# Gated cross-attention and experts on one core: the last two pairs' softmax sums by products with ones, and three weight remainders on GpSimd

**Trace summary.** The page is one execution under the profiler, slowest core; times in us unless marked ns, Lnnn a source line. Parts: engine busy times, 40 slices in busy tenths (PEclk is TensorE's granted clock), DMA queues, the critical chain, the costliest instruction groups (busy, mean ns, idle before and its releaser), DMA issues.

```text
span 714.1 us, 14356 instructions
## 1 busy us (share of the span) xinstructions
PE 654.0 (92%) x5392; PEld 491.8 (69%) x5392; DVE 526.4 (74%) x1074; ACT 374.0 (52%) x581; POOL 354.2 (50%) x450
## 2 busy tenths in 40 slices
PE   5779999999989889899999999999999999779994
PEld 4656666666778777676777767777677776557884
DVE  5767887776598887798677777778889778746533
ACT  3656776665543444554464455545554446416652
POOL 3294444450034422566667566765666566680131
PEclk9779999999999999999999999999999999999997
DMA  8200000000300003000001000002000002010211
GB/s 187 25 0 2 2 2 3 2 2 1 120 3 1 0 1 111 2 1 1 2 1 31 16 2 16 17 14 61 1 3 1 1 2 60 21 51 12 67 49 56
DMA packets 35268, 16.97 MB, mean 24 GB/s; under 512 B 12824, under 2 KB 33648, under 8 KB 35072
## 3 DMA queue, kind: packets, MB, share of 16 engines
q1 hardware_dynamic: 33680, 14.94, 8.0%
q0 software_dynamic: 512, 1.05, 0.5%
q10 hardware_dynamic: 1008, 0.07, 0.1%
HBM read 12.05 MB, written 3.93 MB: 22 GB/s over the span
## 4 chain that ended last, share of the span: by engine, by line
PE 67%; DVE 20%; issue 6%; POOL 2%; ACT 1%; DMA 1%; SPq 0%; POOLq 0%; DVEq 0%; ACTq 0%
PE ps L1938 64%; DVE o L1638 3%; DVE pmax L1625 2%; PE ps L1949 2%; DVE mx L1308 2%; DVE kql L1613 1%; DVE exm L1504 1%; DVE pmax L1622 1%; POOL y_tok L726 1%; POOL xs_scratch L718 1%; PE ps L2042 1%; DMA raw<-in_L_xattn_Wproj_dram 1%; PE ps L2587 1%; DVE wsel L1501 0%; DVE rt_y L1415 0%
## 5 line engine op out<-in xcount | busy, mean ns | idle before, releaser
L1015 ACT ACTIVATE p<-ps 128x1024 f32<-128x1024 f32 x96 | 96.5, 1025 | 151.2 <-PE ps L1938 151.2
L752 POOL TENSOR_TENSOR acc<-p 128x256 f32<-128x256 f32 x128 | 94.9, 773 | 74.3 <-ACT p L1015 74.2
L1938 PE MATMUL ps<-p,v 128*64 128x256 f32 (+1 forms) x1280 | 123.4, 384 | 0.8 <-DVE xr L1334 0.6
L1938 PE MATMUL ps<-kqh 64*128 64x256 f32 (+1 forms) x640 | 111.3, 374 | 13.6 <-DVE pmax L1622 4.0
L758 POOL TENSOR_TENSOR acc<-acc,p 128x256 f32<-128x256 f32 x128 | 91.8, 749 | 54.2 <-ACT p L1015 54.1
L1622 DVE TENSOR_REDUCE pmax<-ps 128x2 f32<-128x1024 f32 x64 | 78.2, 1222 | 33.5 <-PE ps L1938 33.4
L1308 DVE TENSOR_REDUCE mx<-ps 128x1 bf16<-128x512 f32 x128 | 82.5, 687 | 26.6 <-PE ps L1938 26.0
L1938 PEld LDWEIGHTS ps<-p,v 128*64 128x64 f32 (+1 forms) x1280 | 66.1, 126 | 46.8 <-issue 15.3
L1938 PEld LDWEIGHTS ps<-kqh 64*128 64x128 f32 x640 | 62.6, 193 | 43.1 <-issue 34.4
L655 POOL TENSOR_SCALAR q<-qst,rmask 128x256 fp32r<-128x256 f32 x64 | 58.8, 939 | 59.2 <-ACT qst L775 59.2
L879 ACT ACTIVATE p<-ps 128x1024 f32<-128x1024 f32 x64 | 65.5, 1025 | 23.1 <-PE ps L1938 21.5
(11 more groups left out here) (318 smaller groups left out, 1431.5 us busy)
## 6 DMA issues: line engine op xcount, KB each, us to landing
w_raw<-in_L_ffn_W_dram SPq DMA_DIRECT2D x8, 256.0 KB, 2.7
ys_scratch<-y SPq DMA_DIRECT2D x22, 64.0 KB, 1.5
ctx_all<-in_ctx_dram SPq DMA_DIRECT2D x4, 256.0 KB, 5.6
raw_kv<-in_L_xattn_Wkv_dram SPq DMA_DIRECT2D x1, 1024.0 KB, 4.9
ctx_all<-in_L_ffn_W_dram SPq DMA_DIRECT2D x4, 256.0 KB, 3.6
w_raw_late<-in_L_ffn_W_dram SPq DMA_DIRECT2D x4, 256.0 KB, 3.8
xs_scratch<-xnA SPq DMA_DIRECT2D x1, 832.0 KB, 4.5
xs_rawA<-xs_scratch SPq DMA_DIRECT2D x3, 256.0 KB, 3.2
```

Source lines behind the costliest of these rows:

```text
L752: ins = pool.tensor_tensor(acc1[:, at], p1[:, s, 0, at], p1[:, s, 1, at], ALU.add)
L1015: act.activation(p1[:, g % 2, u, :], bank(2 * (n % 2), 2), ACT.Exp, scale=SCALE1).then_inc(a_exp1.sem, 1)
L1938: return pe.matmul(o, lhsT, rhs, start=start, stop=stop)
```

**Old kernel.**

| | us |
|---|---|
| time, median of 3 runs | 718.05 (717.65 to 720.27) |
| time of the profiled execution | 715.89 |
| its span | 714.1 |
| TensorE busy | 654.0 (92%) |
| VectorE busy | 526.4 (74%) |
| ScalarE busy | 374.0 (52%) |
| GpSimd busy | 354.2 (50%) |
| chain that ended last: TensorE / VectorE / GpSimd | 67% / 20% / 2% |

**Computes.**

```python
x = x + tanh(g_xattn[0]) * L0_xattn(layernorm(x), ctx)      # 16 heads of 8
x = x + tanh(g_ffn[0])   * L0_ffn(layernorm(x))             # 8 LoRA experts, top 2
x = x + tanh(g_xattn[1]) * L1_xattn(ctx, layernorm(x))      # 16 heads of 64
x = x + tanh(g_ffn[1])   * L1_ffn(layernorm(x))             # 8 experts, top 1

# L1_xattn: 4 batches, 256 queries, 512 + 256 keys
dots = einsum('bhid,bhjd->bhij', q, k) * scale
out = einsum('bhij,bhjd->bhid', softmax(dots, axis=-1), v)  # then @ Wout
# L1_ffn: every token through its one expert
h = gelu(x @ W1[e] + b1[e])                                 # 128 -> 512
y = h @ W2[e] + b2[e]                                       # 512 -> 128
```

**Patch.** For the last two pairs (UNFOLDED = 30) GpSimd makes no additions; TensorE multiplies all six blocks of p with ones, accumulating in PSUM. The last three experts' W2 remainders are made on GpSimd after the scatters, in two instructions each, instead of on VectorE after the last pair. On TensorE the sums of pair 31 stand right behind its values, and the first group of slots is turned ahead of the output products. The waits of the first Gelu, the first hidden remainder and the first down product follow.

```diff
@@ -282,6 +282,8 @@
         TURN_SLOTS = (1, 5, 9, 11, 14, 18)
         EXP_SLOT = 4
         RANK_AT = (bank(7)[:, NQ:NQ + (TOKEN_TILES[0] + 1) * E], bank(7)[:, 0:(TOKEN_TILES[1] + 1) * E])
+        UNFOLDED = G1 - 2
+        LOW_ON_POOL = 3
         onecol = ident[:, MAXROW:MAXROW + 1]
         TURN_BANK = [4] + [7] * (B - 1)
         ROUTE_BANK = [5] + [7] * (B - 1)
@@ -744,6 +746,8 @@
                 s = g % 2
                 if g == G1 - 2:
                     scattered(0, xnA, range(TOKEN_TILES[0]))
+                if g >= UNFOLDED:
+                    continue
                 pool.wait_ge(a_exp1.sem, a_exp1.after(g, 2))
                 if g >= 1:
                     pool.wait_ge(g_fold.sem, g)
@@ -763,6 +767,12 @@
                 a = acc1[:, :].rearrange("p (j n q) -> p j n q", j=2, n=2)
                 pool.tensor_tensor(fold1[:, s, :, :], a[:, :, 0, :], a[:, :, 1, :], ALU.add).then_inc(g_fold.sem, 1)
 
+            for e in range(E - LOW_ON_POOL, E):
+                pool.wait_ge(a_ffnH.sem, E + e + 1)
+                for c in range(FC // 2):
+                    ins = pool.tensor_tensor(w2_hl[:, e, 2 * c:2 * c + 2, 1, :], w2_raw(e)[:, 2 * c:2 * c + 2, :],
+                                             w2_hl[:, e, 2 * c:2 * c + 2, 0, :], ALU.subtract)
+                ins.then_inc(g_wlow.sem, 1)
             spread_hot(0)
             scattered(1, xnB3, range(TOKEN_TILES[1]))
             spread_hot(1)
@@ -1114,7 +1124,7 @@
             def gelu(tile):
                 act.wait_ge(e_up.sem, tile + 1)
                 if tile == 0:
-                    act.wait_ge(g_acc.sem, g_acc.after(G1, 0))
+                    act.wait_ge(g_acc.sem, g_acc.after(UNFOLDED, 0))
                 if tile >= 2:
                     act.wait_ge(e_hidT.sem, tile - 1)
                 act.activation(hid1[:, tile % 2, :], bank(UP_BANK[tile % 2]), ACT.Gelu).then_inc(a_gelu.sem, 1)
@@ -1766,7 +1776,7 @@
             def hidden_low(tile):
                 dve.wait_ge(a_hidH.sem, tile + 1)
                 if tile == 0:
-                    dve.wait_ge(g_acc.sem, g_acc.after(G1, 0))
+                    dve.wait_ge(g_acc.sem, g_acc.after(UNFOLDED, 0))
                 if tile >= 2:
                     dve.wait_ge(e_down.sem, tile - 1)
                 dve.tensor_tensor(hidT_l[:, tile % 2, :], bank(HID_BANK[tile % 2]), hidT_h[:, tile % 2, :],
@@ -1894,7 +1904,7 @@
                 if g in W2_PAIRS:
                     w2_low(W2_PAIRS.index(g))
                 if g == G1 - 1:
-                    for e in range(2, E):
+                    for e in range(2, E - LOW_ON_POOL):
                         w2_low(e)
             slots_low(0)
             divide1(G1 - 1)
@@ -2448,9 +2458,16 @@
                 ins.then_inc(e_pv1.sem, 1)
 
             def sums1(g):
-                pe.wait_ge(g_fold.sem, g + 1)
-                for j in range(2):
-                    ins = mm(bank(6)[j * D1:(j + 1) * D1, NQ:2 * NQ], onesf[:, :], fold1[:, g % 2, j, :])
+                o = [bank(6)[j * D1:(j + 1) * D1, NQ:2 * NQ] for j in range(2)]
+                if g >= UNFOLDED:
+                    for k in range(TK):
+                        for j in range(2):
+                            ins = mm(o[j], onesf[:, :], p1[:, g % 2, k // 2, j * BANK + (k % 2) * NQ:j * BANK + (k % 2 + 1) * NQ],
+                                     k == 0, k == TK - 1)
+                else:
+                    pe.wait_ge(g_fold.sem, g + 1)
+                    for j in range(2):
+                        ins = mm(o[j], onesf[:, :], fold1[:, g % 2, j, :])
                 ins.then_inc(e_den1.sem, 1)
 
             def outputs1(b):
@@ -2590,7 +2607,8 @@
             def down1(tile):
                 pe.wait_ge(d_hidL.sem, tile + 1)
                 if tile == 0:
-                    pe.wait_ge(d_ffnL.sem, 2 * E)
+                    pe.wait_ge(d_ffnL.sem, 2 * E - LOW_ON_POOL)
+                    pe.wait_ge(g_wlow.sem, 4 + LOW_ON_POOL)
                 if tile >= 2:
                     pe.wait_ge(d_y.sem, tile - 1)
                 o = y_psum(tile)
@@ -2613,8 +2631,7 @@
                 if g >= 1:
                     values1(g - 1, (0, 1, 2, 3))
                     values1(g - 1, (4, 5))
-                    if g < G1:
-                        sums1(g - 1)
+                    sums1(g - 1)
                 if g < G1:
                     if g + 1 < G1:
                         max1(g + 1, 2)
@@ -2657,9 +2674,8 @@
 
             expert = list(experts_in(0))
             pe.wait_ge(d_route.sem, d_route.after(0, 5))
+            slots_turn(0)
             outputs1_pairs(B - 1, range(NPAIR - 1))
-            slots_turn(0)
-            sums1(G1 - 1)
             up1(0)
             for tile in range(SLOTS_ALL):
                 ahead = tile + 1 < SLOTS_ALL and tile + 1 != SLOT_TILES[0]
```

**Outcome.** About level: a run takes 0.36% less time than it did.

The changed kernel took 714.54 us (median of 22 runs, 711.5 to 716.75), the kernel before 715.96 us over as many (713.61 to 720.27). The ratio is 0.9964, with a 95% interval of 0.9949 to 0.9979: about 2.6 us faster, between 1.5 and 3.7. The ratio goes with the means (716.74 and 714.19 us); the medians lie only 1.42 us apart, as single runs scatter over 5 to 7 us. The three runs of before with 718.05 us in the middle, from which the forecast started, lay about 2 us above the longer series. The profiled execution took 715.28 us, its span is 713.2 us.

What follows compares the result with a forecast made beforehand. The prediction took TensorE and the work feeding it as the bound: pair 30's sums 2.1 us earlier, most given back to the second set of ones products, about 1.2 us left; 718.05 - 1.2 = 716.9 us, range 715.1 to 718.8.

Steps and rivals of the forecast that it cites:

- the wait: TensorE's 3.72 us idle after pair 30's values, waiting for GpSimd's folded additions; the change was to remove it.
- second set of products with ones: Pair 31's sums on TensorE: 2.74 us, to take back most of the 2.1 us, leaving about 1.2 us.
- the early turn: First slots turned before the output products: copy and remainder hide behind these, removing a 0.77 us wait.
- the remainders: Three remainders moved from VectorE to GpSimd, which makes them where VectorE waits; counted as nothing.
- the term for pair 30's sums: Pair 30's sums on TensorE end near 630.8 instead of 632.9 us: 2.1 us earlier.
- the base: Time of the kernel before from which the forecast subtracted its gain: 718.05 us.
- The rival to the slow side: TensorE runs both sets of ones products at 1.2 GHz: about 722.4 us; chance of over 0.5% slower 0.05.

**Why the prediction was wrong in size.**

**The main cause, as measured.** Two things shorten the stretch between pair 29's values and the first up product: pair 30's sums no longer wait for GpSimd, and the first slots' turn hides behind the output products. The stretch was 29.02 us before; it is 25.88 us in one profile of the changed kernel and 27.38 us in another. With the turn put back behind the output products the kernel took 716.53 us, a ratio of 0.9994 (0.9971 to 1.0017) to before, and the stretch is 29.41 us: without the turn the gain is gone. With the turn alone added to the kernel before it took 714.92 us, a ratio of 0.9973 (0.9951 to 0.9994), of which the profile shows 1.03 us: 27.99 instead of 29.02. With pair 31 folded on GpSimd again, and pair 30 not, it took 712.57 us, a ratio of 0.9933 (0.9904 to 0.9962). The timed ratios do not tell the whole change (0.9964, 0.9949 to 0.9979) from the turn alone. That pair 30's earlier sums bring something of their own is read from the profiles: pair 31's values start 17.01, 18.51 and 19.83 us behind pair 29's in three profiles with both parts, 20.27 us with the turn alone and 20.73 us before.

**Right: the wait falls, and part of it is given back.** The forecast was that pair 30's sums come about 2.1 us earlier, that a second set of products with ones takes part of it back ("most" in its words, 0.9 us by its own sum), and that the early turn saves the bare copy and remainder. In the second profile of the changed kernel, in which the clock fell at pair 30's scores as it did before, pair 31's values start 634.77 - 616.26 = 18.51 us behind pair 29's, against 635.18 - 614.45 = 20.73: 2.22 us earlier, forecast 2.1. From there to the first up product it is 8.87 us against 8.29: 0.58 given back, forecast 0.9. The sum is 1.6 us, forecast 1.2. The second set by itself costs 1.83 us (with pair 31 folded again the time from pair 30's sums to the first up product fell from 13.95 to 12.12 us), and the turn by itself returns 2.00 us (15.95 us without it).

**Right: the remainders count for nothing.** With all six on VectorE the time from pair 30's sums to the first up product stayed at 13.95 us, and VectorE still waited 2.47 us for the first turned slots. That holds where GpSimd makes no additions. With the turn alone added to the kernel before, VectorE's six remainders, slowed beside the additions, ended at 639.64 us, the turned slots' remainder stood right behind them, and TensorE waited 0.61 us for it. What the moved remainders are worth with pair 31 folded was not run.

**Wrong: the size of the term for pair 30's sums.** The forecast put 2.1 us on it; in profiles it is 3.7, 2.2 or 0.9 us. It was counted from the start of pair 30's values at 625.21 us in the one profile of before, as if that start were the same in every execution. It is not, for TensorE's granted clock falls from 2.4 to 1.2 GHz at the scores ahead of it in some executions and not in others: in six of eight profiles of kernels that are the same up to there. Where it fell, the products took 0.41 us instead of 0.28 and pair 30's values started 10.8 to 11.1 us behind pair 29's, and without it 9.3. Before the change this made no difference, because the folded tile ended the wait: its sums started 17.30, 17.33 and 17.30 us behind pair 29's values in three profiles, one of them without the fall. With products with ones TensorE's own pace decides: 11.93 us without the fall, 13.43 to 13.47 with it (three profiles), 14.75 in one execution where the lower clock lasted longer. So the term is worth about 3.7 us in the first case (pair 31's values 17.01 us behind pair 29's instead of 20.73), 2.2 in the second, about 0.9 in the third. The forecast priced the second case alone. The gain of the whole stretch is then 3.1, 1.6 or 0.3 us, and the timed 2.6 us (1.5 to 3.7) lies between. How often the clock falls there is not known. The mean granted clock over 22 runs of the changed kernel is 0.983, as in its profile without the fall, but 0.982 in the one with it, which is too close to tell, and it also holds the low clock at the start of the kernel (0.84 over the first 55 us before). So the 2.6 us is explained in its range, not to the tenth.

The clock can fall a second time, after the wait for the folded tile. It fell after waits of 3.72 and 2.64 us and not after one of 2.39 us, and in none of the five profiles without that wait. Where it was absent, with the turn alone added to the kernel before, pair 31's values started 0.46 us earlier (20.27 instead of 20.73 us). So up to 0.46 us of the changed kernel's gain can be the absence of this fall. Filling the wait with twelve unused products left the time as it was (717.11 us, ratio 0.9993), but the clock fell all the same behind what was left of the wait, so that run does not price the clock. What the profiles show of the first fall is that it counts only on a stretch where TensorE is the limit, and it is the products with ones that made it one.

**Wrong: the base.** 716.9 us was 1.2 us under the median of three runs, 718.05. Over 22 runs the kernel before took 715.96 us, 2.1 us less. This is the term that took the result out of the stated range: 718.05 less the measured 2.6 us would be 715.5, inside it. From a base of 715.96 the same 1.2 us would have given 714.8, against 714.54 measured; that closeness is between medians, and the ratio says 2.6 us. The forecast took its base from three runs whose own spread was 2.6 us.

**The rival to the slow side did not come.** Products with ones at 1.2 GHz would have cost 2 x 2.8 us. Their rows show 2.76 us for twelve in every profile, and the granted clock is 1.00 from 625 to 640 us in the changed kernel's first profile.

**What to carry to other kernels.**

Before pricing a wait, follow both chains that meet at its end back to a common start, and measure from there: a slack on the waiting side (here TensorE's clock) is invisible as long as the other side is late, and becomes time, or gain, once it is not. Work that replaces a late helper should go only where the engine stands idle: the same twelve products moved pair 31's values 2.2 us forward (profiles with the clock's fall in both) when they stood where TensorE had waited 3.7 us, and cost 1.8 us for pair 31, where it had not waited. When the copy of a result hangs on one short turn, put the turn ahead of long independent work; that move of one line was worth 2.0 us of the stretch in the changed kernel, and 0.6 us where the next limit, VectorE's remainders, stood close behind. Take the base of a forecast from many runs: the medians of 3 and of 22 runs of one kernel lay 2.1 us apart, more than the 1.2 us forecast.

**What the runs showed of the hardware.**

TensorE's clock fell after a stretch with several short waits and none long. In the second profile of the changed kernel the granted clock is 0.84 from 620 to 625 us and 0.82 from 625 to 630; ahead of it TensorE had waits of 0.98, 1.08, 0.58 and 0.52 us. In the first profile, with waits of 0.98, 1.08, 0.59 and 0.52 us, it did not fall there. The same program is thus 1.5 us slower or faster in one place, with the clock as the one difference seen. The Trainium skill, page "TensorE: Matmul & The Clock Gate", section "What's actually happening", says of the clock's ramp at the start of a kernel that "it's run-variable". The two profiles show the same in the middle of one, with 11.93 and 13.43 us for the same work.

VectorE's remainders from two tiles in SBUF slow down beside GpSimd's additions. The four late ones took 4.62 us before, beside the additions of pair 31, and 2.58 us with GpSimd doing no additions there; GpSimd's four additions took 4.25 us beside them and 2.78 us for four beside which VectorE made no remainders. Before the change (timeline of VectorE):

```profile
636.25 4.62 DVE L1757 TENSOR_TENSOR w_hl<-w_raw_late,w_hl 128x512 fp32r<-128x512 f32 x4
```

With all remainders on VectorE and the additions gone:

```profile
634.16 2.58 DVE L1767 TENSOR_TENSOR w_hl<-w_raw_late,w_hl 128x512 fp32r<-128x512 f32 x4
```

The Trainium skill, page "SBUF — State Buffer", section "Who interferes with whom", says that a VectorE instruction with two inputs in SBUF contends with a GpSimd instruction that reads SBUF. The rows agree. In the kernel before it cost no time, because VectorE still waited 1.55 us behind them. With the turn alone added to that kernel the four took 5.16 us, VectorE had no wait left, and TensorE waited 0.61 us for what stood behind them.
